# Feed-forward tiles issued between the steps of a two-layer LSTM

## The edit

The 16 steps are unrolled, and the later stages of a finished tile are issued between them. Tile j's projection is issued in step 2j+3, its norms and the quantising of its rows in the two steps after that, the gate products of tiles 0 to 4 in steps 8, 9, 10, 12 and 14, and the inner turns and down products of tiles 0 to 3 in steps 11, 12, 13 and 15. Weights are quantised two pieces a step, with two sets of buffers. In a step TensorE does layer 0's recurrent product, layer 1's turn, the turns of a tile, layer 1's products, layer 0's turn, the next input product, and then the tile's matmuls. The gates of a layer have one PSUM bank instead of two, and the gate and up products one set of three banks. SiLU is made from tanh, with one more VectorE operation. States and inputs are read in place, and the products with the zero states of step 0 are left out. Matmuls that only kept TensorE busy in this stretch are gone.

TensorE's steps:

```diff
-            with e.Fori(2, T - 2, 2) as t:
-                for k in range(2):
-                    recurrent0(t + k, k)
-                    turn_state(1, t + (k - 1))
-                    layer1(t + (k - 1), 1 - k)
-                    turn_state(0, t + (k + 1))
-                    input_part(t + (k + 1), 1 - k)
...
+        QUANT = (8, 9, 10, 12, 14, 16)
+            for t in range(T):
+                if t == T // 2:
+                    e.wait_ge(xt3_ready, G)
+                if t:
+                    recurrent0(t)
+                if t >= 2:
+                    turn_state1(t - 2)
+                if t in QUANT:
+                    turn_xq(QUANT.index(t))
+                if t in (11, 12, 13, 15):
+                    turn_hq((11, 12, 13, 15).index(t), (t - 3) // 2 if t % 2 else t // 2 - 1)
+                if t == 7:
+                    turn_gu(2)
+                if t:
+                    layer1(t - 1)
+                turn_state0(t)
+                if t + 1 < T:
+                    input_part(t + 1)
+                if t == 6:
+                    turn_gu(0)
+                    turn_gu(1)
+                if t in (8, 9, 10):
+                    turn_dn(t - 8)
+                if t in (11, 12, 13, 15):
+                    down((11, 12, 13, 15).index(t))
+                if t >= 3 and t % 2:
+                    projection((t - 3) // 2)
+                if t in QUANT:
+                    gate_up(QUANT.index(t))
```

VectorE's steps, and the gate:

```diff
+            for t in range(T):
+                lstm_pre(0, t + 1)
+                if t >= 4 and t % 2 == 0:
+                    skip_stats(t // 2 - 2)
+                if t >= 5 and t % 2:
+                    last_scale((t - 5) // 2)
+                lstm_cell(0, t + 1)
+                if 2 * t < WP:
+                    weights_steps(2 * t)
+                    weights_scale(2 * t + 1)
+                if t:
+                    lstm_pre(1, t)
+                    if t >= 4 and t % 2 == 0:
+                        gained(t // 2 - 2)
+                    lstm_cell(1, t)
...
+                if t >= 4 and t % 2 == 0:
+                    final_rows(t // 2 - 2)
+                if t - 1 in QUANT:
+                    inner_round(QUANT.index(t - 1))
+                if t >= 5 and t % 2:
+                    rows_unit((t - 5) // 2)
+                    rows_round((t - 5) // 2)
+                if t in QUANT:
+                    inner_scales(QUANT.index(t))
...
-                e.tensor_tensor(x, ff_silu, ps[:, GB * (j % 2):GB * (j % 2 + 1)].rearrange("p a b -> p (a b)")[:, INNER:2 * INNER],
-                                ALU.mult).then_inc(gu_used, 1)
+                link(e.scalar_tensor_tensor(x, ff_tanh, 1.0, gu[:, 0:INNER], ALU.add, ALU.mult))
+                e.tensor_tensor(x, x, gu[:, INNER:2 * INNER], ALU.mult).then_inc(gu_used, 1)
```

ScalarE's steps, the part of the projection:

```diff
+                if t >= 3 and t % 2:
+                    gelu((t - 3) // 2)
+                if t >= 3 and t % 2:
+                    exp_back()
```

More of the change, by code:

```diff
@@ L452, in _ @@
             inverse_root(GT + 2, 2)
[L455 to L466, removed]
+            pool.wait_ge(xn3_ready, TILES)
             for j in range(TILES):
@@ L480, in weights_round @@
             def weights_round(p):
+                x, steps = wf_x[p % 2], wf_tmp[p % 2]
                 pool.wait_ge(wq_magic, p + 1)
-                pool.tensor_tensor(wf_x, wf_x, wf_tmp, ALU.add).then_inc(wq_sum, 1)
+                pool.tensor_tensor(x, x, steps, ALU.add).then_inc(wq_sum, 1)
                 pool.wait_ge(wq_sum, p + 1)
-                pool.tensor_tensor(wf_x, wf_x, wf_tmp, ALU.subtract).then_inc(wq_diff, 1)
-                pool.wait_ge(ffw_in, 32)
+                pool.tensor_tensor(x, x, steps, ALU.subtract).then_inc(wq_diff, 1)
@@ L502, in _ @@
[L502 to L515, removed]
+                pool.tensor_tensor(weight_blocks(p), x.rearrange("p (b k) -> p b k", k=BLK),
+                                   bc(wf_scale[p % 2].unsqueeze(2), [P, WN // BLK, BLK]), ALU.mult).then_inc(wq_ready, 1)
@@ L516, in _, with skip @@
+            def skip(j):
                 pool.wait_ge(gelu_ready, j + 1)
-                pool.tensor_tensor(xn[:, j], xn[:, j], xtp4[:, j], ALU.add).then_inc(skip_added, 1)
+                pool.tensor_tensor(xn[:, j], xn[:, j], gelu_out[:, j % 2], ALU.add).then_inc(skip_added, 1)
             def times_blocks(x, factors, n, ready):
@@ L521, in times_blocks, with weights_low, low_xq @@
                 pool.tensor_tensor(xb, xb, bc(factors.unsqueeze(2), [P, n // BLK, BLK]), ALU.mult).then_inc(ready, 1)
[L524 to L536, removed]
+            def weights_low():
+                for cc in range(DC):
+                    pool.wait_ge(gu_high, cc + 1)
+                    pool.tensor_tensor(gu_parts[:, 1, cc], wgu_t[:, cc], gu_parts[:, 0, cc].bitcast(F32), ALU.subtract
+                                       ).then_inc(gu_low, 1)
+            def low_xq(j):
+                pool.wait_ge(xqt_raw, j + 1)
+                pool.wait_ge(xqt_ready, j + 1)
+                pool.tensor_tensor(xq_parts[:, j % 2, 1], xq_raw[:, j % 2], xq_parts[:, j % 2, 0].bitcast(F32),
+                                   ALU.subtract).then_inc(xq_low, 1)
             def inner_unit(j):
@@ L555, in residual @@
                 pool.tensor_tensor(res[:, j % 2, 0:D], res[:, j % 2, 0:D], h[:, j], ALU.add).then_inc(res_ready, 1)
[L557 to L577, removed]
+            weights_unit(0)
+            for t in range(T):
+                if t in QUANT:
+                    low_xq(QUANT.index(t))
+                if t >= 4 and t % 2 == 0:
+                    inverse_root(t // 2 - 2, 1)
+                if 2 * t < WP:
+                    weights_round(2 * t)
+                    weights_unit(2 * t + 1)
+                    weights_round(2 * t + 1)
+                    if 2 * t + 2 < WP:
+                        weights_unit(2 * t + 2)
+                if t >= 4 and t % 2 == 0:
+                    inverse_root(t // 2 - 2, 1)
+                if t == 7:
+                    weights_low()
+                if t - 1 in QUANT:
+                    inner_scaled(QUANT.index(t - 1))
+                if t >= 5 and t % 2:
+                    rows_scaled((t - 5) // 2)
+                if t in (11, 12, 13, 15):
+                    residual((11, 12, 13, 15).index(t))
+                if t >= 3 and t % 2:
+                    skip((t - 3) // 2)
+                if t in QUANT:
+                    inner_unit(QUANT.index(t))
+            inverse_root(6, 1)
+            inverse_root(6, 1)
+            low_xq(5)
+            rows_scaled(6)
+            inner_unit(5)
+            residual(4)
+            low_xq(6)
+            inner_scaled(5)
+            skip(7)
+            inverse_root(7, 1)
+            inverse_root(7, 1)
+            residual(5)
+            rows_scaled(7)
+            inner_unit(6)
+            low_xq(7)
+            inner_scaled(6)
+            inner_unit(7)
+            residual(6)
+            inner_scaled(7)
+            residual(7)
         @block.scalar
@@ new lines, in keep_state1, with gelu @@
+            def keep_state1(t):
+                e.wait_ge(h_turned[1], t + 1)
+                e.activation(yt[:, :, t * SEQ:(t + 1) * SEQ], ps[:, 2, P:2 * P].rearrange("p (c b) -> p c b", c=DC),
+                             ACT.Identity).then_inc(hT_ready[1], 1)
+            def gelu(j):
+                e.wait_ge(lp_ready, j + 1)
+                if j >= 2:
+                    e.wait_ge(skip_added, j - 1)
+                e.activation(gelu_out[:, j % 2], ps[:, 0 if j == TILES - 1 else 6, 0:D], ACT.Gelu).then_inc(gelu_ready, 1)
@@ new lines, in exp_back, with keep_gu, high_gu @@
+            def exp_back():
+                e.activation(lgs[:, 0], lgs[:, 1], ACT.Exp)
+            def keep_gu(n):
+                e.wait_ge(wq_turned, n + 1)
+                w = min(4, GU - 4 * n)
+                bank = 5 if n == 1 else 3
+                for cc in range(DC):
+                    ins = e.activation(wgu_t[:, cc, 512 * n:512 * n + P * w], ps[:, bank + cc, 0:P * w], ACT.Identity)
+                ins.then_inc(wqt_ready, 1)
+            def high_gu():
+                e.wait_ge(wqt_ready, 3)
+                for cc in range(DC):
+                    e.activation(gu_parts[:, 0, cc], wgu_t[:, cc], ACT.Identity).then_inc(gu_high, 1)
@@ new lines, in keep_dn, with last_norm @@
+            def keep_dn(i):
+                e.wait_ge(wq_turned, 4 + i)
+                if i < 2:
+                    e.activation(wd_t[:, 2 * i:2 * i + 2, :].rearrange("p a b -> p (a b)"), ps[:, 7], ACT.Identity
+                                 ).then_inc(wqt_ready, 1)
+                else:
+                    e.activation(wd_t[:, 4, :], ps[:, 7, 0:D], ACT.Identity)
+                    e.activation(wd_t[0:64, 5, :], ps[0:64, 7, D:2 * D], ACT.Identity).then_inc(wqt_ready, 1)
+            def last_norm(j):
+                e.wait_ge(last_scales, j + 1)
```

(270 more changed lines are left out.)

415 lines of the change are left out of this document (99 added, 316 removed).

## The program it belongs to

```python
# LSTM, for each of 16 steps and each of two layers (64 sequences, width 256)
gates = x @ w_ih.T + h @ w_hh.T + bias            # 64 x 1024
i, f, g, o = exp(gates[0]), exp(gates[1]), tanh(gates[2]), sigmoid(gates[3])
c = f * c + i * g
h = o * tanh(c)                                   # layer 1's input; layer 1's h is the output
# behind it
x = gelu(lstm_out @ proj_w.T + proj_b) + input_seq
h = h + layernorm(x) * ln_g + ln_b
# feed-forward on layernorm(h); q rounds blocks of 16 to eight FP4 levels
xq = q(x)
gate, up = xq @ q(w_gate).T, xq @ q(w_up).T       # 256 -> 704 each
h = h + q(silu(gate) * up) @ q(w_down).T          # 704 -> 256
```

## The kernel as it stood

| | before |
|---|---|
| time, median of 3 runs | 560.14 us (559.21 to 562.8) |
| profiled execution, its own time | 563.08 us |
| profiled execution, span | 561.3 us |
| PE / DVE / ACT / POOL busy in the span | 497.9 / 416.9 / 153.0 / 230.7 us |

### Profiler output for the unedited kernel

How to read it: one execution, slowest core, us unless ns; L and a number is a source line. 1 busy time by engine, 2 the same in 40 slices (tenths; PEclk the granted TensorE clock), 3 DMA queues, 4 the chain that set the end, 5 groups by cost and what they waited for, 6 DMA issues and landing times.

```text
span 561.3 us, 5914 instructions
## 1 busy us (share of the span) xinstructions
PE 497.9 (89%) x1976; PEld 314.8 (56%) x1976; DVE 416.9 (74%) x758; ACT 153.0 (27%) x328; POOL 230.7 (41%) x246
## 2 busy tenths in 40 slices
PE   5899999998897989959988999999987958967976
PEld 4788888887542556747832232323223546755754
DVE  3499999798589659767735777877741697898980
ACT  0123433223112114530022333333332062322221
POOL 1545555373302523870053444544420325345451
PEclk9999999999797989967998999999987568978986
DMA  8999998511930000100000000000000000000000
GB/s 328 424 420 422 422 378 312 208 63 25 430 150 0 2 1 0 39 0 0 2 0 1 0 0 0 0 0 0 1 2 0 0 0 2 0 0 20 19 20 19
DMA packets 8134, 52.02 MB, mean 93 GB/s; under 512 B 936, under 2 KB 1968, under 8 KB 2992
## 3 DMA queue, kind: packets, MB, share of 16 engines
q1 hardware_dynamic: 8112, 51.74, 22.9%
HBM read 50.69 MB, written 1.05 MB: 92 GB/s over the span
## 4 chain that ended last, share of the span: by engine, by line
PE 46%; DVE 31%; ACT 7%; issue 6%; DMA 5%; POOL 3%; SPq 1%; DVEq 0%; POOLq 0%
PE ps L1273 15%; PE ps L1237 9%; PE ps L1428 5%; PE ps L1336 5%; DMA arena<-in_x 5%; DVE arena L1075 3%; PE ps L1520 3%; PE ps L1490 3%; DVE cst L1084 2%; ACT arena L677 2%; PE ps L1233 2%; DVE arena L936 2%; DVE bst L800 2%; DVE arena L1080 2%; ACT arena L683 2%
## 5 line engine op out<-in xcount | busy, mean ns | idle before, releaser
L1273 PE MATMUL ps<-arena 128*128 128x256 f32 x512 | 114.3, 385 | 8.6 <-DMA arena<-in_x 8.6
L1273 PEld LDWEIGHTS ps<-arena 128*128 128x128 f32 x512 | 98.6, 193 | 23.5 <-DMA arena<-in_x 9.8
L383 POOL TENSOR_TENSOR arena<-arena,pooled 128x2048 f32<-128x2048 f32 x16 | 58.9, 3683 | 63.7 <-DVE pooled L887 63.7
L1428 PE MATMUL ps<-arena,h0T 128*64 128x512 f32 x256 | 64.1, 625 | 0.4 <-ACT h0T L690 0.4
L612 ACT ACTIVATE arena<-arena 128x2048 f32<-128x2048 f32 x16 | 30.6, 1911 | 88.8 <-POOL arena L383 88.8
L882 DVE TENSOR_REDUCE pooled<-arena 128x128 f32<-128x2048 f32 x16 | 36.4, 2277 | 18.9 <-DMA arena<-in_xg 18.9
L1336 PE MATMUL ps<-high,x_high_low 128*128 128x512 f32 x128 | 41.0, 434 | 0.5 <-ACTq L667 0.2
L885 DVE TENSOR_REDUCE pooled<-arena 128x128 f32<-128x2048 f32 x16 | 36.4, 2275 | 4.2 <-PE ps L1237 4.2
L894 DVE TENSOR_REDUCE pooled<-arena 128x128 f32<-128x2048 f32 x16 | 36.4, 2277 | 1.3 <-ACT arena L612 1.3
L1520 PE MATMUL ps<-gu_parts,xq_parts 128*128 128x512 f32 (+1 forms) x144 | 35.6, 406 | 1.3 <-ACT xq_parts L751 1.3
L1075 DVE TENSOR_TENSOR arena<-ps,arena 128x512 f32<-128x512 f32 x32 | 22.0, 686 | 18.1 <-PE ps L1428 17.3
(11 more groups left out here) (181 smaller groups left out, 830.9 us busy)
## 6 DMA issues: line engine op xcount, KB each, us to landing
arena<-in_xg SPq DMA_DIRECT2D x16, 1024.0 KB, 15.7
arena<-in_x SPq DMA_DIRECT2D x15, 1024.0 KB, 13.8
arena<-in_lstm_w SPq DMA_DIRECT2D x1, 4096.0 KB, 22.2
arena<-in_convw SPq DMA_DIRECT2D x3, 1024.0 KB, 17.0
arena<-in_experts SPq DMA_DIRECT2D x1, 2048.0 KB, 7.6
arena<-in_w_gu SPq DMA_DIRECT2D x1, 1408.0 KB, 10.7
params<-in_params SPq DMA_DIRECT2D x1, 1038.0 KB, 25.7
arena<-in_convw SPq DMA_DIRECT2D x2, 512.0 KB, 6.1
```

What stands on the lines that cost most here:

```text
L383: pool.tensor_tensor(xg[n % XG], xg[n % XG], bc(mean[:, c % 2, cc * CR + r0:cc * CR + r0 + P].unsqueeze(2), [P, P, BS]), ALU.subtract).the ...
L1273: ins = e.matmul(ps[:, 2 * (c % 2) + o, 0:CR], convw[:, k, cc, o * P:(o + 1) * P], xin[:, k // 4, k % 4, cc], start=(k == 0 and cc == 0), ...
L1428: ins = e.matmul(ps[u * SEQ:(u + 1) * SEQ, bank], src[:, cc], lstm_w[:, w, cc, u], start=(start and cc == 0), stop=(stop and cc == DC - 1))
```

## Forecast, written ahead of the run

TensorE filled the LSTM stage before; with tile work moved in, VectorE's in-order list was to delay the steps. The sum was 560 - 134 + 80 + 71 - 4 = 573 us, range 548 to 595 us.

## Measured

Slower: a run takes 2.5% more time than it did.

| | before | after |
|---|---|---|
| time, median of 4 runs | 560.71 us (559.21 to 562.8) | 574.76 us (573.25 to 576.09) |
| ratio to before, 95% interval | | 1.0247 [1.0202, 1.0292] |
| profiled execution, its own time / span | 563.08 / 561.3 us | 573.25 / 571.3 us |
| PE / DVE / ACT / POOL busy in the span | 497.9 / 416.9 / 153.0 / 230.7 us | 477.6 / 422.8 / 171.5 / 232.0 us |

What follows compares the result with a forecast made beforehand.

Steps and rivals of the forecast that it cites:

- VectorE sets the steps: LSTM steps: VectorE runs in order, so tile work queues behind the second cell and the next step's bias addition waits.
- TensorE gets no slower, and its gaps behind the LSTM go: LSTM steps and behind: TensorE can take about five and a half tiles' work without slowing, and its later gaps vanish.
- 80 us more in the steps: LSTM steps: five and a half tiles at 13 us of VectorE add 72 us, waits for matmuls and turns about 8.
- 71 us behind the steps where 134 stood: Behind last step: 33 us VectorE work, about 10 for last layer 1 step, projection and GELU, 28 for last tile's run.
- 4 us from an earlier start: LSTM start: an earlier start and leaving out the two products of zero states save about 4 us.
- The strongest way to the other side: LSTM steps: tile work fills VectorE's waits, TensorE stays the limit, steps grow about 50 us, 543 us; faster by over 1%: 0.27.

## Review

### Why the prediction was right

573 us were forecast, 574.76 us measured: slower, and near the middle of the range. The main cause of the loss is that work which lay beneath a full TensorE before now stands on VectorE's list between the steps. The largest single piece that the runs isolate is the quantising of the weights, two pieces a step instead of one. Without it, on VectorE and GpSimd, the changed kernel took 551.2 us instead of 574.76, and the old one 556.2 us instead of 560.1: it costs 23.6 us in the new schedule and 4 us in the old one. The difference is 19.6 us by these medians, where the change made the kernel 14 us slower, and 15.1 us by the spans of the profiled executions, where it made it 10.0 us longer. Without the quantising in either kernel, moving the tiles into the steps neither gains nor loses anything clear.

Point by point (a step begins with VectorE's bias addition of layer 0, and there are steps 0 to 15):

- VectorE sets the steps, because tile work stands in line ahead of the next bias addition: right as a mechanism, too general as a rule. In steps 1 to 3 VectorE's list ran through, but for the cell's short waits for ScalarE, 5.19 us each half step. In step 15 layer 1's last bias addition stayed behind VectorE's tile work even when TensorE's products for it were put 5.9 us earlier in the step. But with the rounding of the tiles left out, 15.4 us of VectorE work less in steps 8 to 14, those steps became only 1.3 us shorter.
- TensorE gets no slower, and its gaps behind the LSTM go: this was wrong. In the steps with a tile's gate products the chain of waits goes through TensorE (busy for 18.4 of 19.1 us in step 12) and from there through ScalarE and VectorE; in the odd steps 9 to 13 it goes through VectorE. With five of six down products left out, steps 8 to 14 took 107.3 us instead of 106.5, because in steps 12 and 14 TensorE then waited 3.5 us for rows and ran the next products at the lower clock, eight of them in 3.49 us instead of 1.94 in step 12. Behind layer 1's last bias addition TensorE was idle for 21.9 of 59.7 us, and in the kernel before for 26.4 of 138.5 us. From the first bias addition to the end of the span it was idle for 33 us before and 62 us after.
- 80 us more in the steps, 72 of tile work and 8 of waits: steps 1 to 15 grew by 89 us. VectorE got 66.9 us more to do in them, near the 72, but its idle time grew by 22 us, from 33.6 to 55.8. The sum had no term for the weights, whose doubled pace accounts for about 15 of the 89 us: with the quantising left out of both kernels these steps grew by 74 us (192.0 against 117.7).
- 71 us behind the steps where 134 stood, 63 less: mis-sized. The stretch from layer 1's last bias addition shrank by 78.8 us, to 59.7. The sum had 43 us for VectorE's remaining work, the last layer 1 step, projection and GELU, and 28 us for the last tile's run from its gate on. These took 37.1 and 22.6 us. The 43 us counted 6.8 us of VectorE work that lies in the last tile's own run, and the 28 us, read from the kernel before, held the turn and the down products of the tile before it as well, from 542.46 to 550.14 us.
- 4 us from an earlier start: almost none. The first bias addition came 5.2 us earlier, but step 0 took 4.9 us longer, so step 1 began at 298.67 us, where it had begun at 298.93 us.
- These misses, +9, -16 and +4 us, nearly cancel: the sum said 13 us more, the spans differ by 10.0 and the medians by 14. The direction was well founded; that the sum fell within 2 us of the time was partly luck.
- The strongest way to the other side, that tile work falls into VectorE's waits, the steps grow by only 50 us and the time is 543 us: not so. Even with the weights' quantising left out of both kernels, steps 1 to 15 grew by 74 us, and 77.5 us less behind them only just paid for it.

The change also dropped the matmuls that only kept TensorE busy. No run puts them back. The granted clock from the first bias addition to layer 1's last was 0.97 before and 0.94 after, and behind that 0.78 and 0.77, so the clock may have a part in the loss; no run separates it.

### What to carry to other kernels

When work moves from behind a loop into its steps, count what already hides in the steps as well: here the weights' quantising cost 4 us under a full TensorE at one piece a step, and 23.6 us at two pieces a step with the recurrence's next operation queued behind it. Two engines that were both near full do not merge into one stretch at the sum of either: hand-offs in order alternate between them, and here relieving either one alone gave steps 8 to 14 back 1.3 us or nothing (no run relieved both). Leaving a suspect out of both kernels, not only the new one, tells a cost that the change laid open from one that was always paid.

### What was not expected of the hardware

Two small operations of VectorE in a weight piece, scalings of 128 x 19 values, took 176 and 248 ns in the kernel before and 528 and 564 ns after, while the reduction ahead of them and the reciprocal between them kept their 461 and 276 ns. The scalings are L1099 and L1103 before, L1101 and L1105 after. Groups of the kernel before, from 303 to 400 us, the first of them an operation of the cell, and of the kernel after, from 298 to 345 us:

```profile
L1080 DVE TENSOR_TENSOR arena<-arena,cst 128x128 f32<-128x128 f32 x24 | 13.5, 561 | 11.6 <-ACT arena L677 11.6
...
L1103 DVE TENSOR_SCALAR arena<-arena 128x19 f32<-128x19 f32 x12 | 3.0, 248 | 0.4
L1099 DVE TENSOR_SCALAR arena<-arena 128x19 f32<-128x19 f32 x12 | 2.1, 176 | 0.4
```

```profile
L1105 DVE TENSOR_SCALAR arena<-arena 128x19 f32<-128x19 f32 x9 | 5.1, 564 | 0.3
L1101 DVE TENSOR_SCALAR arena<-arena 128x19 f32<-128x19 f32 x8 | 4.2, 528 | 0.3
```

After, GpSimd's additions on the other set of weight buffers run at that very time, one of 0.83 us from 312.54 us and one of 0.83 us from 313.44 us, beside the scalings at 312.87 and 313.74 us. Each scaling ends within 0.03 us of the addition beside it, at 313.40 and 314.30 us; the reduction (312.37 us) and the reciprocal (313.43 us) had begun before an addition did. Over 14 pieces that is an estimated 9 us of VectorE time (0.35 and 0.32 us a piece, from these rows).

This did not come on top. In the kernel before, GpSimd's operations on a piece ran beside layer 1's cell instead, where the products L1080 and L1084 averaged 561 and 468 ns; with the quantising left out of that kernel the same two averaged 315 and 293 ns. Over the 28 cells of steps 1 to 14 that is an estimated 12 us, which lay under a full TensorE. So the delay moved to other operations, and by these rows it did not grow. No run separated it from the rest of the quantising.

The Trainium skill (GPSIMD Engine Reference, section 1, Specifications) says that GpSimd shares its SBUF interfaces with VectorE and contends with VectorE instructions that run in a two-port mode or have two SBUF inputs. The trace agrees that some operations slow down beside GpSimd's and others do not, and does not show which mode they ran in.

TensorE's clock fell behind waits that had not been there before: after the 5.23 us wait in step 15 a layer's eight products took 3.68 us, at the 1.2 GHz level, where they take 1.94 us at 2.4 GHz, and the granted clock of that step is 0.83. With the weights not quantised in the changed kernel, its clock in steps 1 to 7 was 1.00 instead of 0.90.
